# Sigmoid attention followed by an expert feed-forward: the order of the last two heads, the pace of the Q products, and where the projection's first product is issued

### What does this kernel compute?

```python
def attention(x, Wq, Wk, Wv, Wo):            # H = 32 heads, DH = 128, one K and one V for all heads
    Q = (x @ Wq.T).reshape(B, S, H, DH).transpose(0, 2, 1, 3)
    K, V = x @ Wk.T, x @ Wv.T
    Qr = Q * cos + _rotate_half(Q) * sin     # RoPE; the same for K
    Kr = K * cos + _rotate_half(K) * sin
    for i in range(0, S, 256):               # windows of 512 tokens, half overlapping
        attn = sigmoid(Qr[i:i+512] @ Kr[i:i+512].T * scale)
        wout = (attn / attn.sum(-1)) @ V[i:i+512]
        # overlapping windows blended: (1 - alpha) * previous + alpha * wout
    return out @ Wo.T

x = x + _layernorm(attention(_layernorm(x), Wq, Wk, Wv, Wo))
x = x + _layernorm(ffn(x))                   # x @ W_base.T + bias + 8 gated low-rank experts
```

### Which lines change?

The last eight groups change their order: heads 30 and 31 with chunks 0 and 1 come first, then both heads with chunks 2 and 3. The Q groups follow the same order, and everything that took head and chunk from the group's number takes them from the list `GRP`. The pace of the Q products is spread over NP - 2.5 groups instead of NP - 1, so the last Q part stands one and a half groups of steps earlier. The last loads of the attention output wait for stores two groups apart and are issued after the group of head 31 and chunk 0 (or 1) instead of after the third-last group; the wait for the weight conversions (`pc_ld`), with the load of the first weight block behind it, moves from Q of (31, 0) to Q of (30, 3). On VectorE `a_form(0, 5)` and `a_form(0, 2)` move from behind the attention to behind the transposes' copies of groups 124 and 125. On TensorE the first product is cut into eight parts of eight matmuls; four stand among the last steps of group 127, four behind the value products of the last group. The arithmetic is the same.

The diff (`a_form` is defined ahead of `combine` now, with the same body; of the VectorE part that moved with it, only the loop over the steps is shown, and in it the last four lines are new):

```diff
--- before.py
+++ after.py
@@ -25,6 +25,9 @@
 RAMPH = 2
 RQ = 9
 NX = 20
+GRP = [(g // 4, g % 4) for g in range(NP - 8)]
+GRP += [(H - 2 + n, 2 * h + i) for h in range(2) for n in range(2) for i in range(2)]
+POS = {ni: g for g, ni in enumerate(GRP)}
 GW = 137
 NU = 128
 
@@ -56,7 +59,7 @@
 
 def attention_stream():
     out = []
-    qparts = [("q", n, i, p) for n in range(RAMPH, H) for i in range(4) for p in range(8)]
+    qparts = [("q",) + GRP[g] + (p,) for g in range(4 * RAMPH, NP) for p in range(8)]
     done = 0
     for g in range(NP + 2):
         steps = []
@@ -68,11 +71,15 @@
             if k == 3 and g >= 2:
                 steps.append(("t", g - 2))
         for k, step in enumerate(steps):
-            want = int((g + k / len(steps)) * len(qparts) / (NP - 1))
+            want = int((g + k / len(steps)) * len(qparts) / (NP - 2.5))
             while done < min(want, len(qparts)):
                 out.append(qparts[done])
                 done += 1
             out.append(step)
+            if g == NP - 1 and k >= 7:
+                out.append(("o", len([e for e in out if e[0] == "o"])))
+            if g == NP and k < 4:
+                out.append(("o", len([e for e in out if e[0] == "o"])))
     return out
 
 
@@ -361,15 +368,19 @@
 
             for ev in ATT:
                 if ev[0] == "t":
-                    n, i = ev[1] // 4, ev[1] % 4
-                    sp.wait_ge(ot_dv, ev[1] + 1)
+                    g = ev[1]
+                    n, i = GRP[g]
+                    sp.wait_ge(ot_dv, g + 1)
                     sp.dma_start(out=s_at.ap()[i, n % 2, :, n // 2, :],
-                                 in_=OT[i]).then_inc(at_st[i], 16)
-                    if ev[1] == NP - 3:
-                        sp.wait_ge(at_st[0], 16 * H)
+                                 in_=OT[g % 4]).then_inc(at_st[g % 4], 16)
+                    if (n, i) == (H - 1, 0):
+                        sp.wait_ge(at_st[0], 16 * (H - 1))
+                        sp.wait_ge(at_st[2], 16 * (H - 1))
                         at_load("11", 0, 14, 16, 0)
                         at_load("12", 1, 14, 16, 0)
-                        sp.wait_ge(at_st[1], 16 * H)
+                    elif (n, i) == (H - 1, 1):
+                        sp.wait_ge(at_st[1], 16 * (H - 1))
+                        sp.wait_ge(at_st[3], 16 * (H - 1))
                         at_load("22", 2, 14, 16, 1)
                         at_load("21", 3, 14, 16, 1)
                 elif ev == ("q", H - 1, 0, 7):
@@ -377,13 +388,15 @@
                     sp.wait_ge(at_st[0], 16 * 28)
                     at_load("11", 0, 0, 14, 0)
                     at_load("12", 1, 0, 14, 0)
-                    sp.wait_ge(pc_ld, 16 * 83)
-                    b_load(0, "s22")
                 elif ev == ("q", H - 1, 1, 7):
                     sp.wait_ge(r_pe, ROPE_IDX["q", H - 1, 1] + 1)
                     sp.wait_ge(at_st[1], 16 * 28)
                     at_load("22", 2, 0, 14, 1)
                     at_load("21", 3, 0, 14, 1)
+                elif ev == ("q", H - 2, 3, 7):
+                    sp.wait_ge(r_pe, ROPE_IDX["q", H - 2, 3] + 1)
+                    sp.wait_ge(pc_ld, 16 * 83)
+                    b_load(0, "s22")
                 elif ev == ("q", H - 1, 3, 7):
                     sp.wait_ge(r_pe, NROPE)
                     b_load(0, "s12")
@@ -617,6 +630,20 @@
                 else:
                     query(ev)
 
+            def first_product(part):
+                tt, k0 = part // 2, 8 * (part % 2)
+                if part == 0:
+                    pe.wait_ge(r_ac, NROPE)
+                    pe.wait_ge(b_ld["s22"], 16)
+                    pe.wait_ge(fa0_dv, 1)
+                    pe.wait_ge(fa_dv, 1)
+                for k in range(k0, k0 + 8):
+                    mm = pe.matmul(psum(0, 0, tt // 2)[:, tt % 2, :], FA[AM[0][5]][:, k, 128 * tt:128 * tt + 128],
+                                   BS[BR[0]["s22"]][:, 256 * k:256 * k + 256],
+                                   start=(k == 0), stop=(k == 15))
+                if part % 4 == 3:
+                    mm.then_inc(c_pe, 1)
+
             pe.wait_ge(v_ac, 5)
             pe.wait_ge(s_ones, 1)
             for ev in ATT:
@@ -624,12 +651,12 @@
                     query(ev)
                 elif ev[0] == "s":
                     g, k = ev[1], ev[2]
-                    i = g % 4
+                    i = GRP[g][1]
                     x = 6 * g + k
                     bank = pb[2 + x % 3]
                     q = QR[g % RQ]
                     if k == 0:
-                        pe.wait_ge(r_dv, ROPE_IDX["q", g // 4, i] + 1)
+                        pe.wait_ge(r_dv, ROPE_IDX["q", GRP[g][0], i] + 1)
                     if x >= 3:
                         pe.wait_ge(sig_ac, x - 2)
                     if k in (0, 5):
@@ -661,6 +688,8 @@
                                            PT[g % 2][:, c0:c0 + 128], VT[:, 4 * i + r, 0:129],
                                            start=(h == 0), stop=(h == 1))
                     mm.then_inc(pv_pe, 1)
+                elif ev[0] == "o":
+                    first_product(ev[1])
                 else:
                     g = ev[1]
                     pe.wait_ge(comb_dv, 2 * g + 2)
@@ -777,20 +806,7 @@
             for C in range(NCP):
                 hs, c = C // 8, C % 8
                 for p in range(7):
-                    if C == 0 and p == 0:
-                        pe.wait_ge(b_ld["s22"], 16)
-                        pe.wait_ge(fa0_dv, 1)
-                        for tiles, k0, k1 in (((0, 2), 0, 14), ((0, 2), 14, 16), ((1, 3), 0, 16)):
-                            if k0:
-                                pe.wait_ge(fa_dv, 1)
-                            for tt in tiles:
-                                for k in range(k0, k1):
-                                    mm = pe.matmul(psum(0, 0, tt // 2)[:, tt % 2, :], FA[AM[0][5]][:, k, 128 * tt:128 * tt + 128],
-                                                   BS[BR[0]["s22"]][:, 256 * k:256 * k + 256],
-                                                   start=(k == 0), stop=(k == 15))
-                                if tt % 2:
-                                    mm.then_inc(c_pe, 1)
-                    else:
+                    if C > 0 or p > 0:
                         product(C, p)
                     if c == 7 and hs in (1, 2) and p == 4:
                         gate(hs + 1, 0)
@@ -862,9 +878,10 @@
                     g, k = ev[1], ev[2]
                     x = 6 * g + k
                     masked = {}
-                    if g % 4 == 0 and k == 0:
+                    i = GRP[g][1]
+                    if i == 0 and k == 0:
                         masked = dict(bias=mask_sb[:, 0:1])
-                    if g % 4 == 3 and k == 5:
+                    if i == 3 and k == 5:
                         masked = dict(bias=mask_sb[:, 1:2])
                     ac.wait_ge(s_pe, x + 1)
                     if k == 0 and g >= 2:
@@ -1021,7 +1038,7 @@
                     rope(ROPE_IDX["k", ch], KR[:, c0:c0 + 512], COS[:, c0:c0 + 512], SS[:, c0:c0 + 512], False)
 
             def q_rope(n, i):
-                g = 4 * n + i
+                g = POS[n, i]
                 c0 = 512 * i + 256
                 if g >= RQ:
                     v.wait_ge(s_pe, 6 * (g - RQ + 1))
@@ -1042,94 +1059,6 @@
                     k_rope(ev[1])
                 elif ev[0] == "q" and ev[3] == 7:
                     q_rope(ev[1], ev[2])
...
+            for ev in ATT:
+                if ev[0] == "q":
+                    if ev[3] == 7:
+                        q_rope(ev[1], ev[2])
+                    if ev == ("q", H - 1, 3, 7):
+                        v.wait_ge(a_ld["11"], 16)
+                        v.wait_ge(a_ld["12"], 16)
+                        v.tensor_tensor(FF[AM[0][5]][:, 0:7168], FF[AM[0][3]][:, 0:7168],
+                                        FF[AM[0][7]][:, 0:7168], op=OP.add).then_inc(fa0_dv, 1)
+                elif ev[0] == "pv":
+                    if ev[2] in (1, 3):
+                        combine(ev[1], ev[2] // 2)
+                elif ev[0] == "t":
+                    g = ev[1]
+                    v.wait_ge(t_pe, g + 1)
+                    if g >= 4:
+                        v.wait_ge(at_st[g % 4], 16 * (g // 4))
+                    v.tensor_copy(OT[g % 4], pbt[7][:, 0:512]).then_inc(ot_dv, 1)
+                    if g == NP - 4:
+                        a_form(0, 5)
+                    if g == NP - 3:
+                        a_form(0, 2)
...
@@ -1332,8 +1353,6 @@
 
             v.wait_ge(pv_pe, 4 * NP)
             b_form(0, 3)
-            a_form(0, 5)
-            a_form(0, 2)
             for C in range(NCP):
                 hs, c = C // 8, C % 8
                 if C == NCP - 1:
```

More of the change, by code:

```diff
@@ L1044, in vector_program, with a_form @@
                     q_rope(ev[1], ev[2])
+            def a_form(hs, code):
+                m = AM[hs]
```

(29 more changed lines are left out.)

### What does the profiler show before the change?

One profiled execution on the slowest core, in us unless ns is written; L12 is line 12 of the kernel. 1 busy time (PEld: TensorE's weight loads), 2 busy tenths in 40 slices (PEclk: granted clock), 3 DMA queues, 4 the chain that ended last, 5 costly groups with the idle time before them and its releaser, 6 DMA issues.

```text
span 3308.4 us, 70534 instructions; the slowest of 8 cores (3292.3 to 3308.4 us)
## 1 busy us (share of the span) xinstructions
PE 3089.7 (93%) x25840; PEld 2315.9 (70%) x25840; DVE 2197.1 (66%) x4871; ACT 1156.6 (35%) x1870; POOL 140.6 (4%) x271
## 2 busy tenths in 40 slices
PE   2899999999999999978999999999999999999994
PEld 1665555555555555537888888888888789888882
DVE  5855666666666666648555687665686666777775
ACT  2535665666666666631000022233023331100004
POOL 1000000000000000000000000000000000011100
PEclk9999999999999999989999999999999999999997
DMA  9909668558665765683233546555455556367679
GB/s 167 156 4 129 109 105 115 103 104 127 112 113 109 116 121 108 95 185 122 90 103 128 178 180 210 186 200 196 169 197 174 175 193 233 112 188 228 196 240 347
DMA packets 121760, 506.32 MB, mean 153 GB/s; under 512 B 14544, under 2 KB 66768, under 8 KB 84944
## 3 DMA queue, kind: packets, MB, share of 16 engines
q0 software_dynamic: 30512, 246.65, 37.6%
q1 hardware_dynamic: 90912, 255.16, 23.3%
HBM read 529.09 MB, written 203.50 MB: 221 GB/s over the span
## 4 chain that ended last, share of the span: by engine, by line
PE 81%; DVE 7%; DMA 4%; DVEq 4%; ACT 2%; issue 2%; another core or an unknown queue 0%; SPq 0%; ACTq 0%; POOLq 0%
PE pb L743 40%; PE pb L572 26%; PE pb L660 5%; PE pb L644 3%; DVE stx L981 3%; DMA s_at<-WREG 1%; PE pb L766 1%; PE pb L717 1%; DMA XREG<-ss_in 1%; PE pb L638 1%; ACT XREG L952 1%; PE pb L670 1%; PE pb L640 1%; PE pb L749 1%; ACT BIG L952 1%
## 5 line engine op out<-in xcount | busy, mean ns | idle before, releaser
L743 PE MATMUL pb<-WREG,BIG 128*128 128x256 bf16 x12160 | 1370.6, 274 | 0.0
L743 PEld LDWEIGHTS pb<-WREG,BIG 128*128 128x128 bf16 x12160 | 1192.6, 98 | 140.8
L572 PE MATMUL pb<-BIG,WREG 128*128 128x512 bf16 x4256 | 1093.1, 382 | 5.9 <-DMA WREG<-wq 5.9
L572 PEld LDWEIGHTS pb<-BIG,WREG 128*128 128x128 bf16 x4256 | 398.2, 98 | 346.6 <-issue 16.6
L872 ACT ACTIVATE WREG<-pb 128x512 bf16<-128x512 f32 x704 | 415.4, 599 | 296.9 <-PE pb L644 227.1
L895 ACT COPY XREG<-pb 128x512 f32<-128x512 f32 x158 | 90.8, 586 | 818.6 <-PE pb L743 420.9
L660 PEld LDWEIGHTS pb<-XREG,WREG 128*128 128x128 bf16 x3072 | 220.8, 98 | 115.5 <-issue 5.9
L882 ACT COPY XREG<-pb 128x387 f32<-128x387 f32 x512 | 246.6, 482 | 154.5 <-PE pb L660 150.5
L660 PE MATMUL pb<-XREG,WREG 128*128 128x129 bf16 x3072 | 263.9, 221 | 1.9 <-ACT WREG L872 1.2
L743 PE MATMUL pb<-BIG 128*128 128x256 bf16 x2112 | 243.7, 274 | 0.0
L743 PEld LDWEIGHTS pb<-BIG 128*128 128x128 bf16 x2112 | 207.1, 98 | 24.6
(11 more groups left out here) (162 smaller groups left out, 2710.2 us busy)
## 6 DMA issues: line engine op xcount, KB each, us to landing
WREG<-s_w SPq DMA_DIRECT2D x96, 1024.0 KB, 6.3
WREG<-wq POOLq DMA_DIRECT2D x32, 1024.0 KB, 12.1
s_w<-wo POOLq DMA_DIRECT2D x32, 1024.0 KB, 25.7
s_w<-wb POOLq DMA_DIRECT2D x32, 1024.0 KB, 20.0
BIG<-s_w SPq DMA_DIRECT2D x32, 1024.0 KB, 6.9
BIG<-xin POOLq DMA_DIRECT2D x20, 1024.0 KB, 62.4
s_x<-xin POOLq DMA_DIRECT2D x16, 1024.0 KB, 28.3
s_at<-WREG SPq DMA_DIRECT2D x128, 128.0 KB, 10.0
```

Source lines behind the costliest of these rows:

```text
L572: mm = pe.matmul(bank[:], lhs[:, kt * 128:kt * 128 + 128], BT[:, x0:x0 + 4, kt * 128:kt * 128 + 128], start=(kt == 0), stop=(kt == KT - 1))
L743: mm = pe.matmul(out, stationary(hs, unit, k, tt), b[:, 256 * k:256 * k + 256], start=(k == 0), stop=(k == 15 and not moe))
```

### How fast was the old version?

| | |
|---|---|
| time before, median of 3 | 3310.23 us (3309.4 to 3672.23) |
| profiled execution: its time, and the span of its slowest core | 3310.15 us, 3308.4 us |
| spans of the eight cores | 3292.3 to 3308.4 us |
| busy share of TensorE, VectorE, ScalarE, GpSimd | 93%, 66%, 35%, 4% |
| last Q RoPE ends | 1496.4 us |
| first product of the projection (L788) runs | 1513.15 to 1521.63 us |
| chain that ended last, by line | projection L743 40%, Q L572 26%, value products L660 5%, scores L644 3% |

### Did it help?

The edit saved 0.55% of the run time.

The changed kernel takes 3304.2 us (median of 20 executions), the kernel before 3329.57 us (median of 20); the ratio is 0.9945, with a 95% interval of 0.9925 to 0.9965. This ratio flatters the change: seven of the 20 executions of the kernel before lie at 3327 to 3337 us, and none of them has a profile that would say why. The profiled executions took 3310.15 us before and 3305.93 us after (spans of the slowest core 3308.4 and 3304.3 us), and side by side on another chip the ratio was 0.9977 (0.9965 to 0.9990).

What follows compares the result with a forecast made beforehand. RoPE waits held TensorE until Q ended, then VectorE set the pace. The second product would start at 1400 + 62 + 35 = 1497 us, not 1521.6; 25 us gained, less 4, gave 3289 us, range 3277 to 3303.

Steps and rivals of the forecast that it cites:

- the first mechanism: Around the end of attention: keeping Q about 2.5 groups ahead removes score products' waits for their own group's RoPE, 24.2 us.
- the 4 us that I took off for waits on stores and loads: End of attention: 4 us deducted from the gain, since last stores and loads have less time under the weight conversions.
- the gain at the start of the projection: At the projection's second product: it starts at 1497 us instead of 1521.6, 25 us earlier.
- The waits for RoPE should go: End of attention: seven waits of score products for RoPE, 24.2 us, should go with Q about 2.5 groups ahead.
- TensorE works without a gap until Q ends, 62 us on, at 1462 us: From 1400 us to the end of Q: 78 - 16 = 62 us of TensorE work at full clock.
- The lower clock: From 1400 us to the first product's end: lower granted clock behind each idle stretch, estimated to cost 9 us.
- 35 us from there to the second product: From the last Q to the second product: VectorE bounds with RoPE, combines, copies and sums, 35 us; TensorE's work about 16.
- Moving the first product and the two sums under the end: End of attention: first product within TensorE's 16 us under VectorE's 35 us, which include moved sums of 0.7 and 4.5 us.
- From 1520 us on TensorE is never idle, so the gain lasts to the end: Projection: no TensorE idle time from 1520 us on, so the 25 us gained at the second product last.

### Why was the prediction wrong?

I forecast 3289 us and the measured time is 3304.2 us, outside the range of 3277 to 3303. The direction was right and so was the first mechanism; the gain was taken far too large. Two steps failed: the 4 us that I took off for waits on stores and loads should have been 13 us, and the gain at the start of the projection did not last to the end, where 7.4 us of it were lost.

**The main cause.** The longer lead of Q took the RoPE waits away (24.2 us before, none after) and is the whole gain: with nothing but the new pace on the kernel before, the time on one chip was 3295.3 us, against 3311.6 us for the kernel before. The other parts of the change gave more than half of it back: the full change took 3304.8 us there, and 3298.3 us with the first product whole and the sums behind attention again. And the pace could not give all that I counted on: in the trace of the full change TensorE is idle for 31.7 us in the 260 us around the end of attention, hardly less than the 34.4 us of before, because waits for RoPE became waits for stores of the attention output (VectorE waits 19.8 us for them) and for the last loads (4.1 us). With the pace alone the late cores (the four that come last into the projection, and set the time) still wait 14.8 to 16.4 us for stores.

**"The waits for RoPE should go": right.** In the kernels with the new pace none is left; with the old pace put back under the rest of the change they are there again, 28.6 us on one late core, and the gain is gone (ratio 0.9996, 0.9979 to 1.0013).

**"TensorE works without a gap until Q ends, 62 us on, at 1462 us": off by 4 us, and by luck no more than that.** The last Q matmul started at 1466.2 us, on the core that set the time. VectorE waited once for 12.9 us in this stretch, for a store, and TensorE was idle for 7.8 us behind it (1430 to 1450 us). So the 62 us of work were themselves set some 4 us too high, and the two errors cancelled in part. The lower clock was put at 9 us, and the granted clock was not lower behind each idle stretch, as I had read it: it was 1.00 from 1400 to 1420 us of the kernel before, with 4.5 us idle.

The output passes through four buffers, and a buffer is free when the store of four groups before has landed. In the kernel before, the store issued at 1398.6 us took 51.5 us to land, and VectorE wanted its buffer back 47.3 us after its issue, so it waited:

```profile
1450.14 0.42 DVE L1094 COPY WREG<-pb 128x512 bf16<-128x512 bf16 x1 [4.24 <-DMA s_at<-WREG]
```

In the full change groups followed each other after some 9.8 us instead of 12 to 18 (stores were issued at 1404.96 and 1414.78 us). The store issued at 1394.9 us took 51.4 us, and VectorE wanted its buffer after 38.6 us: that is the wait of 12.9 us. The longest landing was 52.7 us before and 53.6 us after. I had seen the wait of 4.2 us and not asked what store time stood behind it.

**"35 us from there to the second product" (the projection's second, the first at its own line): right as work and wrong as time.** With the weight conversions (transfers from DRAM to DRAM that go on all through attention) issued earlier, so that none ran under the end, it was 36 us, and no wait for a transfer was left in it. In the full change it was 43.9 us: VectorE also waited 4.8 us for a store and 4.1 us for loads that could only be issued when a store had landed (12.41 and 9.01 us of store, then 3.38 us of load, in the chain that ended last). **This term failed:** I had taken off 4 us for all such waits; together with the 4 us of the step before it was 13. The conversions fill the DMA engines at this time. In 40 us, from 1406 to 1446 us:

```profile
q0 software_dynamic: 226, 4.51, 96.4%
q1 hardware_dynamic: 226, 0.20, 1.7%
```

(queue: packets, MB, share of 16 engines.) Both queues moved the same number of packets, the conversions ones of 20 KB and 96.4% of the engines' time, the stores and loads ones of 0.9 KB. Issued earlier, the conversions left the last stores a median of 1.7 us to land instead of 24.4. The Trainium skill, "DMA: Bandwidth & Descriptors", section "Queues, rings and completion order", states that an engine takes packets from the queues that have work in turn; the equal counts agree with it. The conversions issued earlier moved the store waits ahead as well: from 400 to 1400 us a late core then waited 38.3 us for stores, against 15.5 us on one of the full change.

**Moving the first product and the two sums under the end: no gain.** The prediction put the first product, which ran for 8.5 us before, under VectorE's 35 us and counted that as part of the 25 us. Its 35 us did contain the two sums moved ahead with it (0.69 and 4.42 us measured) and the weight sum of 2.29 us, which had run beside the first product and now stands between the attention and the second product. What I did not do is set one against the other: those 7.4 us are nearly the 8.5. On one chip the late cores came to the second product at 1509.2 us with these moves and at 1507.9 us with the product whole and the sums behind attention: 1.3 us later, not 8 us earlier. The other order of the last heads, with its stores and loads, cost 4.4 us more at that point, against the pace alone (1503.5 us); which of its parts does so was not tried.

**"From 1520 us on TensorE is never idle, so the gain lasts to the end": this step failed.** The reading was wrong to begin with, as it came from 20 us at 1520 us. Later in the projection of the kernel before TensorE is idle for 18.4 us of 300:

```profile
1921.40:2221.40 300.00, 281.58 (x2608) 250.35 (x2607) 207.18 (x242) 92.79 (x77) 13.16 (x25) 0.97 0.51 176
```

And the work behind the second product took longer. From its start to the last weight load for a product with a sum the late cores of the full change take 1721.7 us, those of the pace alone 1715.9 us, those of the kernel with a whole first product 1716.0 us (means, one chip). Of the 5.7 us, 2.4 are lower clock at the start (3.0 on the core of the slowest span): TensorE had been almost idle ahead of the second product (0.58 us busy of 10, at a granted clock of 0.50, the lower of its two levels of 1.2 and 2.4 GHz), and in the first 20 us of it ran 158 matmuls instead of 186. Before, the first product stood there and took a smaller loss: 66 matmuls in 8.48 us at a granted clock of 0.84, some 1.4 us more than at 186 in 20 us. The other 3.3 us lie 700 to 1300 us further on, where TensorE was busy for as long but ran 30 matmuls fewer, at a granted clock of 0.96 against 0.98 in the first half. One core of the kernel before lost the same there, and two late cores in another profile of the full change did not, so what decides it is open and it is not shown to belong to the change.

**The sum** for the profiled executions: 24.6 us forecast (1521.6 less 1497), less 4.2 (Q ends later), less 8.9 (35 became 43.9), less 7.4 (from the second product to the end 1794.2 us instead of 1786.8) gives 4.1 us; the spans of the slowest cores differ by 4.1 us.

### What carries over to other kernels?

When a stall is removed, look for what was hidden behind it: a transfer's time from issue to landing has to fit into the buffers' depth at the new, shorter period, not the old one. Work moved into idle time of one engine gains nothing if it brings its preparation onto the engine that bounds that stretch; write both sums down before moving it. A stretch of 20 us without idle time says nothing of the 1700 us behind it. And time the parts of a change one by one on the same chip: here one changed number was better than the whole change by 9.5 us.

### What did the runs show of the hardware that was not expected?

Queues that share the DMA engines got turns by packets and not by bytes (226 packets of each in 40 us, 4.51 MB against 0.20): beside conversions in packets of 20 KB, 128 KB stores in packets of 0.9 KB took up to 53.6 us to land, and 1.7 us (median) without them. The bulk loads of 1792 KB issued beside the conversions took 58.0 us (median) in the full change and 17.0 us in the kernel before, where they were issued as the conversions ended. Issuing the same conversions earlier moved such waits to earlier groups (38.3 us instead of 15.5 on one core). In both kernels tried so, two cores of one die came 20 us or more late in the profiled execution; these cores had run for 100 us or more at a granted clock of 0.80 or 0.83, where the other six had 0.97 to 1.00, and whether the earlier conversions have a part in it is not shown.
